# Value chunks of an attention moved from the small layers to the stretch between the layers' last turns and the first queries

## What was changed

Four positions, one in each layer (behind the second small matmul of the first half), get no chunk any more, so that five chunks of values, not one, stand behind the layers. Four of the five are cut in two halves of two matmuls and one is whole; three are put between the last turns, the output and the turns for the queries, and the last two between the first queries. The output of a half has four banks of its own, and blocks 4 to 7 are put out ahead of the queries. ScalarE splits the first two query weights within the last layer and the third one behind the last turns' evictions. VectorE takes the statistics of a half right behind its sum, no longer both halves behind both sums. The context moves from 64 to 80 KB of each partition and the value weights from 80 to 112 KB, so their loads and the first load of an output weight get other waits. `x_rest` stands earlier in VectorE's program, with its body unchanged.

```diff
 KVL = 8
-KV_EMPTY = (1 + 1 * KVL + 5, 1 + 2 * KVL + 5)
+KV_EMPTY = tuple(sorted([1 + 1 * KVL + 5, 1 + 2 * KVL + 5] + [1 + l * KVL + 6 for l in range(4)]))
+KV_LAST = 1 + 4 * KVL
+OUT_BANK = (2, 6, 5, 4)
 NKV, GQ = 8, 4
...
-        ctxT_sb = part(64, KD * B * L).rearrange("p (k n) -> p k n", k=KD)
+        ctxT_sb = part(80, KD * B * L).rearrange("p (h k n) -> p h k n", h=2, k=KD)
         sz = part(80, 2 * KD * D).rearrange("p (i k n) -> p i k n", i=2, k=KD)
...
         wk_sb = part(32, 2 * 512).rearrange("p (s n) -> p s n", s=2)
-        wv_sb = part(80, KD * 1024).rearrange("p (k n) -> p k n", k=KD)
+        wv_sb = part(112, KD * 1024).rearrange("p (k n) -> p k n", k=KD)
         qT = part(80, 2 * GQ * HT).rearrange("p (s j n) -> p s j n", s=2, j=GQ)
...
             sp.wait_ge(S.wout_done, B)
+            sp.wait_ge(S.weff_done, KD)
             load(ctxT_sb, ctxT, S.ctxT_in)
-            sp.wait_ge(S.weff_done, KD)
             load(dw2_sb, dw2, S.dwt_in)
...
-            load(wv_sb, wv, S.wv_in)
             for i in range(NKV):
+                if i == 2:
+                    sp.wait_ge(S.h0_done, 2)
+                    load(wv_sb, wv, S.wv_in)
                 if i >= 2:
...
                 if o >= 0:
+                    if o == 0:
+                        sp.wait_ge(S.kv_ps, 4 * NKV)
                     if o >= 3:
...
-            def keys_values(at):
+            def keys_values(at, half=None):
                 if at in KV_EMPTY:
...
                 n = at - sum(at > e for e in KV_EMPTY)
-                if n >= 2:
+                ks = range(KD) if half is None else range(2 * half, 2 * half + 2)
+                if n >= 2 and half != 1:
                     pe.wait_ge(S.kv_sb, n - 1)
...
                     for k in range(KD):
-                        last = mm(o, wk_sb[:, gi % 2, k * P:(k + 1) * P], ctxT_sb[:, k, h * HT:(h + 1) * HT],
+                        last = mm(o, wk_sb[:, gi % 2, k * P:(k + 1) * P], ctxT_sb[:, h, k, :],
                                   start=(k == 0), stop=(k == KD - 1))
...
                     pe.wait_ge(S.wv_in, 16)
-                    for k in range(KD):
-                        last = mm(o, ctxT_sb[:, k, b * L:(b + 1) * L], wv_sb[:, k, c * 512:(c + 1) * 512],
-                                  start=(k == 0), stop=(k == KD - 1))
-                last.then_inc(S.kv_ps, 1)
+                    for k in ks:
+                        last = mm(o, ctxT_sb[:, b // HB, k, (b % HB) * L:(b % HB + 1) * L],
+                                  wv_sb[:, k, c * 512:(c + 1) * 512], start=(k == 0), stop=(k == KD - 1))
+                if half != 0:
+                    last.then_inc(S.kv_ps, 1)
...
                     keys_values(1 + KVL * l + 6 + h)
-            keys_values(1 + KVL * DEPTH)
-            for h in range(2):
+
+            def last_turn(h):
                 pe.wait_ge(S.d_yn, 4 * DEPTH + h + 1)
...
                     pe.wait_ge(S.d_yT, 2 * DEPTH + b // HB + 1)
-                if b >= 2:
-                    pe.wait_ge(S.x_sum, lnc(3, b - 2))
-                mm(bank[2 + 4 * (b % 2)][:, :], dys[0:DIM, b // HB, (b % HB) * L:(b % HB + 1) * L], dwout_sb,
+                if b == HB - 1:
+                    pe.wait_ge(S.d_yT, 2 * DEPTH + 2)
+                if b >= HB:
+                    pe.wait_ge(S.x_sum, lnc(3, b - HB))
+                mm(bank[OUT_BANK[b % HB]][:, :], dys[0:DIM, b // HB, (b % HB) * L:(b % HB + 1) * L], dwout_sb,
                    start=True, stop=True).then_inc(S.d_out, 1)
+            last_turn(0)
+            keys_values(KV_LAST, 0)
+            last_turn(1)
             for b in range(HB):
                 network_out(b)
-
-
-            pe.wait_ge(S.kv_sb, 4 * NKV)
+            keys_values(KV_LAST, 1)
+            keys_values(KV_LAST + 1)
             NU = 2 * NKV
...
-            for b in range(HB):
-                turn_half(0, b, b % 2)
+            turn_half(0, 0, 0)
+            turn_half(0, 1, 1)
+            keys_values(KV_LAST + 2, 0)
+            turn_half(0, 2, 0)
+            for b in range(HB, B):
+                network_out(b)
+            turn_half(0, 3, 1)
+            keys_values(KV_LAST + 2, 1)
...
-            network_out(HB)
             for j in range(GQ):
-                if HB + j + 1 < B:
-                    network_out(HB + j + 1)
                 query(0, j)
+                keys_values(KV_LAST + 3 + j // 2, j % 2)
             pe.wait_ge(S.x_sum, lnc(3, B - 1))
+            pe.wait_ge(S.kv_sb, 4 * NKV)
             for s in range(SLOTS):
...
             for l in range(DEPTH + 1):
-                if l == DEPTH:
-                    keys_values(1 + KVL * DEPTH)
-
-                    act.wait_ge(S.d_z, 2 * DEPTH)
-                    for j in range(3):
-                        split_q(j)
                 if l < DEPTH:
...
                     av(dys[0:DIM, h, :], bank[4 * h][0:DIM, :], ACT.Identity, scale=wn_, bias=bn_).then_inc(S.d_yT, 1)
+                    if l == DEPTH - 1 and h == 1:
+                        act.wait_ge(S.d_z, 2 * DEPTH)
+                        split_q(0)
+                        split_q(1)
                     if l < DEPTH:
...
+            split_q(2)
+            keys_values(KV_LAST)
+            keys_values(KV_LAST + 1)
             for b in range(HB):
                 turned_half(0, b, b % 2)
+            keys_values(KV_LAST + 2)
...
                 split_q(j + 3)
+                if j % 2:
+                    keys_values(KV_LAST + 3 + j // 2)
             for s in range(SLOTS):
...
-            for n in range(3):
-                rest_q(n)
+                if i == 4 * DEPTH - 1:
+                    rest_q(0)
+                    rest_q(1)
+            rest_q(2)
             for b in range(B):
                 rstd(pool, 3, b)
                 if b >= HB:
...
+            for h in range(2):
+                stats(h)
             for l in range(DEPTH):
-                for h in range(2):
-                    stats(h)
                 for h in range(2):
...
                     dve.wait_ge(S.d_f2read, 2 * l + h + 1)
-            for h in range(2):
-                stats(h)
+                    stats(h)
             for h in range(2):
...
                 for b in range(h * HB, (h + 1) * HB):
-                    ln_a(3, b, bank[2 + 4 * (b % 2)][:, :], S.d_out, b + 1)
+                    ln_a(3, b, bank[OUT_BANK[b % HB]][:, :], S.d_out, b + 1)
                     if b % HB:
                         ln_b(3, b - 1)
+                if h == 0:
+                    x_rest(0, 0, 0)
                 ln_b(3, (h + 1) * HB - 1)
+
+            def x_rest(h, b, bk):
+
+                dve.wait_ge(S.x4_hi, h * HB + b + 1)
+                o = slice(b * L, (b + 1) * L)
+                v.tensor_tensor(xs[:, 1, :, o], bank[bk][:, :].rearrange("p (k t) -> p k t", k=KD),
+                                xs[:, 0, :, o].bitcast(F32), ALU.subtract).then_inc(S.x4_lo, 1)
...
-            for b in range(HB):
+            for b in range(1, HB):
                 x_rest(0, b, b % 2)
...
         "xT": xT, "xtok": x.transpose(1, 0, 2),
-        "ctxT": ctx.reshape(B * L, KD, P).transpose(2, 1, 0), "ctxtok": ctx.transpose(1, 0, 2),
+        "ctxT": ctx.reshape(2, HT, KD, P).transpose(3, 0, 2, 1), "ctxtok": ctx.transpose(1, 0, 2),
         "par": par, "rows": cat([rvals[n] for n, _ in _ROWS]), "four": fourier(),
```

More of the change, by code:

```diff
@@ L1927, in soft_b @@
                                 ALU.mult).then_inc(S.p_norm, 1)
[L1929 to L1934, removed]
             def o_rest(r):
```

## What the kernel has to compute

```
x = layernorm(x + L0_attn(x, ...))          # selective state space layer, 1024 inner channels
x = layernorm(x + L0_xattn(x, ctx, ctx))    # autocorrelation, 9 delays of each channel
x = layernorm(x + L0_ffn(x, ...))           # dequantised 512x512 weight and a low-rank part
x = layernorm(x + L1_attn(x, ...))          # the small layers and the network's output:
    h = x @ Win.T + bin                     #   512 -> 64
    for each of 4 layers:
        y = silu(layernorm(h, ln1_w, ln1_b))
        h = h + sconv(y) * scl              #   a decaying sum along the sequence
        y = layernorm(h, ln2_w, ln2_b)
        h = h + silu(y @ W1.T + b1) @ W2.T + b2      # 64 -> 256 -> 64
    return layernorm(h, lnl_w, lnl_b) @ Wout.T + bout   # 64 -> 512
x = layernorm(x + L1_xattn(x, ctx, ...))    # attention, 32 query heads, 8 key/value heads of 128:
    q = x @ Wq + bq                         #   512 -> 4096
    k, v = split(ctx @ Wkv + bkv)           #   512 -> 2 x 1024; needs the context alone
    return softmax(q k^T / sqrt(128)) v @ Wo + bo
x = layernorm(x + L1_ffn(x, ...))           # one of 8 routed low-rank pairs for each row
```

## Baseline

| what | value |
|---|---|
| time, median of 3 runs | 1420.16 us (1419.8 to 1423.55) |
| profiled execution, its own time | 1422.61 us |
| profiled execution, span | 1420.8 us |
| mean granted clock of TensorE in it | 0.972 of full speed |
| TensorE busy (matmuls) | 1295.8 us, 91% of the span |
| VectorE busy | 927.6 us, 65% |
| ScalarE busy | 730.9 us, 51% |
| GpSimd busy | 646.1 us, 45% |
| chain that ended last, TensorE's share | 66% |

### Its profile

How to read it: one execution, slowest core, us unless ns; L and a number is a source line. 1 busy time by engine, 2 the same in 40 slices (tenths; PEclk the granted TensorE clock), 3 DMA queues, 4 the chain that set the end, 5 groups by cost and what they waited for, 6 DMA issues and landing times.

```text
span 1420.8 us, 18312 instructions
## 1 busy us (share of the span) xinstructions
PE 1295.8 (91%) x6432; PEld 932.2 (66%) x6432; DVE 927.6 (65%) x1690; ACT 730.9 (51%) x1407; POOL 646.1 (45%) x471
## 2 busy tenths in 40 slices
PE   6996887888899889989999997999999999999996
PEld 5874665666667654444655553778877788878874
DVE  4775899988888977895534434544444465555566
ACT  5489998899888831121222222544444434444341
POOL 4129988889878702216511112633333343333221
PEclk9998999999999999999999996999999999999999
DMA  5002200030000060012010000322212122111110
GB/s 173 8 24 89 90 1 1 31 148 1 1 1 0 1 181 15 15 53 97 9 30 8 0 15 30 112 67 75 68 66 75 45 81 76 64 64 61 51 52 30
DMA packets 29641, 71.45 MB, mean 50 GB/s; under 512 B 3408, under 2 KB 3664, under 8 KB 27632
## 3 DMA queue, kind: packets, MB, share of 16 engines
q1 hardware_dynamic: 29552, 70.30, 14.9%
HBM read 68.12 MB, written 2.16 MB: 49 GB/s over the span
## 4 chain that ended last, share of the span: by engine, by line
PE 66%; DVE 14%; ACT 10%; issue 5%; POOL 3%; DMA 1%; SPq 1%; DVEq 0%; POOLq 0%; ACTq 0%
PE psum L493 9%; PE psum L495 9%; PE psum L494 9%; ACT arena L951 6%; DVE arena L1649 4%; PE psum L568 4%; PE psum L899 4%; PE psum L769 4%; PE psum L926 4%; PE psum L763 3%; ACT psum L951 3%; PE psum L593 3%; PE psum L918 2%; PE psum L582 2%; PE psum L663 2%
## 5 line engine op out<-in xcount | busy, mean ns | idle before, releaser
L1649 DVE TENSOR_TENSOR_SCAN arena<-psum,arena 128x512 f32<-128x512 f32 x256 | 298.7, 1208 | 49.1 <-ACT psum L951 49.1
L1381 POOL TENSOR_TENSOR arena<-arena 128x1024 f32<-128x1024 f32 x128 | 300.4, 2369 | 46.7 <-DVE arena L1649 46.5
L1317 POOL TENSOR_TENSOR w_split<-arena,w_split 128x512 fp32r<-128x512 f32 x128 | 168.1, 1331 | 311.9 <-ACT w_split L951 311.8
L568 PE MATMUL psum<-prm,arena 128*128 128x128 f32 x1024 | 167.2, 289 | 67.5 <-DVE arena L1649 44.1
L568 PEld LDWEIGHTS psum<-prm,arena 128*128 128x128 f32 x1024 | 115.4, 144 | 136.6 <-DVE arena L1649 68.3
L951 ACT ACTIVATE arena<-psum,ssmC 128x256 f32<-128x256 f32 x448 | 179.5, 495 | 45.3 <-PE psum L568 45.2
L951 ACT ACTIVATE arena<-arena 128x512 f32<-128x512 f32 (+2 forms) x86 | 64.1, 749 | 224.9 <-DVE arena L1916 224.0
L951 ACT ACTIVATE arena<-psum 128x512 f32<-128x512 f32 (+2 forms) x164 | 92.3, 575 | 169.3 <-PE psum L769 53.7
L951 ACT ACTIVATE psum<-arena,amat 128x508 f32<-128x508 f32 x256 | 170.9, 727 | 0.5 <-DVE arena L1649 0.5
L951 ACT ACTIVATE arena<-psum,prm 128x512 f32<-128x512 f32 (+1 forms) x130 | 90.4, 707 | 142.0 <-PE psum L495 77.4
L582 PE MATMUL psum<-prm,arena 128*128 128x128 f32 x1024 | 137.6, 278 | 0.1
(11 more groups left out here) (225 smaller groups left out, 2422.5 us busy)
## 6 DMA issues: line engine op xcount, KB each, us to landing
arena<-wq SPq DMA_DIRECT2D x64, 256.0 KB, 2.5
arena<-wo SPq DMA_DIRECT2D x64, 256.0 KB, 2.9
arena<-bc_scratch SPq DMA_DIRECT2D x8, 1024.0 KB, 4.8
arena<-win SPq DMA_DIRECT2D x16, 256.0 KB, 3.8
arena<-xT SPq DMA_DIRECT2D x8, 256.0 KB, 6.4
x_tok<-xtok SPq DMA_DIRECT2D x1, 2048.0 KB, 10.7
arena<-wout SPq DMA_DIRECT2D x8, 256.0 KB, 5.9
arena<-ctxtok SPq DMA_DIRECT2D x1, 2048.0 KB, 7.7
```

Of the source, the lines that this page charges most:

```text
L568: last = nc.tensor.transpose(hT[:, c, b % 2, e, :], hst[:, (2 * k + e) % 4, b * L:(b + 1) * L], ident)
L1317: gp.tensor_tensor(out_, whole, hi.bitcast(F32), ALU.subtract).then_inc(done, 1)
L1381: gp.tensor_tensor(bu[:, i % 4, :, :], dtu[:, (2 * j + e) % 4, :].unsqueeze(1).to_broadcast([P, NG, HT]), Brep[:, q * NG:(q + 1) * NG, :], ...
L1649: v.tensor_tensor_scan(hst[:, i % 4, :], bank[decay_slot(i)][:, :], bu[:, (k // NG * 2 + e) % 4, k % NG, :], 0.0, ALU.mult, ALU.add).then_ ...
```

## Expected

The prediction took TensorE to bound the kernel from the small layers to the first scores, except in the slack tail. Four chunks leaving the layers save 14 us, the tail absorbs them with 2 us of waits: about 15 us saved, 1405 us, range 1400 to 1411.

## Timing with the edit

The edit saved 1.6% of the run time.

The changed kernel takes 1400.01 us (median of 4 runs, 1397.61 to 1402.18); the kernel before took 1421.86 us in the runs beside it (median of 4). The ratio is 0.9841, 95% interval 0.9823 to 0.986: faster by 1.6%, or 22.6 us of 1421.86 by the ratio and 21.85 us by the medians. The profiled execution took 1402.18 us, its span is 1400.4 us, and the mean granted clock is 0.977.

A forecast was written before the change was run, and what follows sets the result against it.

The forecast's parts named there:

- the sum for the tail: Tail behind the last layer: 14 us more work into 17 us of slack keeps its length or loses 3 us; 2 us waits allowed.
- the stall that the forecast kept in the layers: Layers: TensorE's present stall of 3.6 us over four turns was kept unchanged.
- the layers are bound by TensorE and give back the whole of four chunks: Layers: four chunks of 3.5 us leave TensorE's path, 14 us, while the layers' own chain hides under the remaining chunk.
- gains 1.6 us: Layers' chain: moving the first half's statistics ahead of the second half's sum takes some 1.6 us off it.
- some 17 us of slack in the tail: Tail: 5.5 us idle at the query weight wait, 2.9 us idle at half clock, 8.5 us lost to that clock.
- 2 us of new waits: Tail: an allowance of 2 us for new waits after the four chunks fill the slack.
- 14 + 1: Whole kernel: 14 us from four chunks leaving the layers, plus the tail's small gain; net about 15 us saved.
- the wait for the third query weight holds up the last turns' evictions: Tail, 850 to 860 us: ScalarE waits 3.37 us for a query weight before evicting; TensorE is idle 5.5 us.
- The forecast's way to the other side: Tail: TensorE still falls to half clock, chunks cost 28 against 8 us idle, layers save 14: 1426 us; slower 0.04.

## Afterwards

### Why the time fell by more than was forecast

The main cause is the place of the four chunks. In the layers (from the first chunk of keys to the chunk behind the last layer's last small matmul) TensorE works with hardly a break, so each chunk there cost its eight records, started every 0.43 us: about 3.4 us, 13.7 us for the four. In the tail (from there to the first scores) it waited for ScalarE and VectorE and ran at half clock for 20 us in the kernel before, so there the same chunks cost nothing. With the chunks alone put back into the layers, all other edits kept, the kernel took 1413.54 us instead of 1400.01: 13.5 us of the 21.85 us gained. In that run the tail, with 13.7 us less work for TensorE, was 45.0 us long against 42.9 with the chunks in it.

The remaining 8 us or so come from the other edits: with the chunks back at their old places the layers were still 3.8 us shorter than in the kernel before, and the tail 4.3 us. Put alone into the kernel before, the later split of the third query weight gave 5.4 us, and with the statistics alone put back to the old order the layers and the tail were 3.6 us longer. These parts were measured in different kernels and need not add up exactly. The four output banks, the earlier `x_rest` and the new order of the tail were not run singly, nor were the moved chunks alone in the kernel before; what each of these is worth stays open.

The forecast was 1405 us, 15 us saved, with a range from 1400 to 1411, worked out from 1420.16 us for the kernel before. The ratio 0.9841 gives 22.6 us saved of the 1421.86 us measured beside the result, and 1397.6 us on the forecast's own base, below the range. The step that failed most is the sum for the tail: it was to become 1 us shorter and became 6.4 us shorter, 42.9 instead of 49.3 us. The second is the stall that the forecast kept in the layers, 2.6 us. The steps one by one:

- That the layers are bound by TensorE and give back the whole of four chunks: right. The forecast put them at 14 us; putting them back made the layers 12.5 us longer, 147.45 against 134.92 us, while the waits of the layers' first turns fell by 0.6 us.
- That the waits of the layers' first turns for VectorE stay at 3.6 us, since the chain loses a chunk above it and gains 1.6 us: this step failed. They fell to 1.0 us. The loss of the chunk was 0.6 us, not 1.6 us in each layer: with the chunks alone put back the waits were 0.4 us. With the statistics alone put back behind both sums the waits were 3.6 us and the layers 2.7 us longer; 3.6 us is also what the kernel before has, so in the old order the chunk made no difference. Its place fits this: it stood between the two halves' second matmuls, and one chunk still covers the chain behind the second half, while the first half's statistics now run ahead of the second half's sum (in the last layer from 831.86 us, and that sum at 833.90). Worth 2.6 us.
- That 14 us of chunks go into some 17 us of slack in the tail, and that 2 us of new waits come, so that the tail becomes 1 us shorter: the mechanism was right, and both sizes failed. The slack was summed from 850 to 880 us alone. The next two stretches of the kernel before, up to the first scores at 895.77 us, hold more of it:

```profile
880.00:890.00 10.00, 10.00 (x33) 6.37 (x32) 4.18 (x10) 2.41 (x4) 3.43 (x4) 0.87 0.08 26
890.00:900.00 10.00, 8.26 (x42) 6.50 (x41) 3.36 (x7) 4.65 (x7) 3.23 (x4) 1.00 0.45 148
```

- There a clock of 0.87 over 10 us costs 1.3 us, and 1.7 us are idle: 3.0 us, so some 20 us of slack. The tail took in 13.7 us of chunks and was still 6.4 us shorter, 20.1 us together. The 2 us of new waits did not come: the only wait of the tail is one of 0.7 us at its end. The 3.0 us of slack left out and the 2 us of waits are 5.0 of the 5.4 us by which the tail went beyond the 1 us that was forecast.
- Summed as measured: 13.7 us for the chunks, 2.6 us for the layers' waits and 6.4 us for the tail are 22.7 us, against 14 + 1 forecast. Both misses lay on the same side, so nothing cancelled.
- That the wait for the third query weight holds up the last turns' evictions: right. With the old split order in the changed kernel, TensorE was idle 3.78 us at that point and the tail 7.2 us longer.
- The forecast's way to the other side, half clock in the tail in spite of the chunks and 1426 us: it did not come about, the granted clock was 1.00 from 840 to 880 us. Without the chunks it does: it was 0.50 over 10 us with them put back into the layers, and 0.56 and 0.58 over 20 us in the kernel before with the split order alone, where no wait in the tail was longer than 2.7 us. So the removal of the one long wait does not hold the clock by itself. The chunks do not either when that wait is there: with the old split order in the changed kernel the stretch from 840 to 850 us, behind the wait, was granted 0.66, and the next 1.00. The clock held through the tail only with both.

### What to carry to other kernels

Work that has no dependence on the place where it stands belongs where its engine waits, and moving it is worth the engine's time at the place it leaves, as far as the new place has room: look for the stretch that is bound by that engine and the one next to it that is not. Count the slack of the second up to the mark that ends it, idle time and reduced clock alike, not just in its worst slices. When a piece of work that hides another engine's chain is taken away, see between which two steps of the chain it stood before putting a price on its loss.

### What the runs showed of the hardware

The granted clock fell in two ways. With the query weights split ahead of the last turns' evictions in the changed kernel, it fell after one idle stretch of 3.78 us: eight records of the output took 5.70 us instead of 3.70, and the stretch from 840 to 850 us was granted 0.66; with steady work behind them the next was granted 1.00. It also fell without a long gap: with the chunks put back, TensorE was busy 6.41 of 10 us, no wait was over 2.2 us, and the next 10 us were granted 0.50. The Trainium skill, "TensorE: Matmul & The Clock Gate", section "What's actually happening", says that the gate has only two levels, and that values between are not levels of their own. The traces agree: the 0.56 to 0.92 of a stretch are means, and single matmuls of the first queries in the kernel with the chunks put back show 0.63 us up to 871 us and 0.39 to 0.40 us from 873 us on.

One stage (a group of matmuls of the autocorrelation), in the same program up to there, took 111.3, 111.4 and 114.8 us in the profiled executions of three kernels; with 114.8 us the stretch from 640 to 650 us was granted 0.50, as it was in the changed kernel's profile, which took 114.8 us as well. In the program of the kernel before it took 111.4 us once, and 114.8 us with the later split alone put in behind it. That is a difference of 3.4 us ahead of anything that the change touches, as much as some edits here are worth, and the reason for reading them by stage lengths.
